# One gathered tile in forty of a graph network's edge pass fetched row by row by the sync engine and ScalarE, in a ring of five

## The chip, the cores and the metric

The kernel runs on one core of one Trainium2 chip. The metric is the device time of one execution in microseconds (us). Before the change the median of three executions is 3368.4 us.

## The reference, cut to what matters

A graph has N = 6250 nodes with 96 features and E = 206250 edges, sorted by their target node `dst`. The first part averages neighbours twice and normalizes; the second, on which nearly two thirds of the time goes, is a gated message pass over all edges and an update of the nodes.

```python
neigh1 = mean_agg(h)                      # segment_sum(x[src], dst) * inv_deg
neigh2 = mean_agg(neigh1)
x = _layernorm(x + 0.5 * neigh1 + 0.5 * neigh2)

edge_input = jnp.concatenate([x[src], edge_attr], axis=-1)        # 206250 x (96 + 32)
messages = _gelu(edge_input @ mW1 + mb1) @ mW2 + mb2
gates = jax.nn.sigmoid(_gelu(edge_input @ gW1 + gb1) @ gW2 + gb2)
aggregated = jax.ops.segment_sum(messages * gates, dst, num_segments=x.shape[0])
update = _gelu(concatenate([x, aggregated]) @ uW1 + ub1) @ uW2 + ub2
h = x + update                            # then normalized with gain ln_g and offset ln_b
out = _layernorm(x + (h - mu) * rsqrt(var + 1e-05) * ln_g + ln_b)
```

## The kernel before, in words

The kernel is written by hand, one instruction stream for each engine, and the streams are tied by semaphores. Nothing is scheduled by a tool: each engine does its work in the order in which it is written.

Its stages are these. A prologue (until about 60 us) sorts out the indices. The first count pass (until about 745 us) builds count matrices (`slabs`) and multiplies them with the node features on TensorE. The second pass (about 780 to 1180 us) loads the stored slabs back, four at a time in the buffers `slabs[0..3]`, and multiplies them with the averaged features: `spread_chunk` on TensorE and VectorE, `reload` and `load_counts` (L514) on the sync engine (SP). A short node stage (1180 to 1245 us) normalizes and computes, for each node, a row of 192 fp32 numbers (768 bytes): the node's share of the first gate layer and of the first message layer. SP stores these rows to the table `hidden_table` in HBM (L541).

The third pass goes over the edges, in 202 groups (NG) of 8 tiles of 128 edges; the last group has 4 tiles, so there are 1612 tiles. A group needs, for each edge, the row of its source node. The ring `hid` holds the rows of RING = 4 groups, place k for the groups g with g mod 4 = k. The streams do this for a group:

- GpSimd (POOL), `gather` (L653): waits for the indices (`idx_loaded[k]`, L654) and for the place to be free (`row_free[k]`, L656), then issues eight indirect DMAs (L660), each of which fetches 128 rows by 128 indices into `hid[:, k, t]`.
- TensorE, `edge_part` (L956): the edge attributes in `ea_sb` times the weights, in PSUM (L963), two groups ahead.
- VectorE, `add_node_part` (L1672): waits for the group's gathers and adds the PSUM part to `hid` in two halves (L1677), two groups ahead. Then `gate_products` (L1684, L1688, and L1624 from `match`) for the next group, `add_windows` (L1636) for this one, and `weigh` (L1695, L1698). `add_windows` ends with `row_free[k]`.
- ScalarE (ACT): Gelu over each half (L1102), two groups ahead, and the Tanh of the gate (L1107), one group ahead.
- TensorE, `sum_windows` (L944): sums the gated rows of a group into a window of 64 nodes.
- SP, `refill3` (L543): when the gathers of a group have landed, it loads the indices (L491) and the edge attributes (L495) of the group four further on.

In its order a VectorE turn for group g adds group g+2, then frees the place of group g. The epilogue (3279 to 3364 us) is the node update and its output.

Of the kernel before, what the change touches and what calls it, by code (L numbers as in the profile page):

```python
# [5 lines left out]
ALU = mybir.AluOpType  # L6
# [5 lines left out]
U32 = mybir.dt.uint32  # L12
AX_X = mybir.AxisListType.X

P = 128
# [7 lines left out]
RING = 4  # L23
# [49 lines left out]

assert NC * C == NT and (NG * GE - E) < GE and NW * W <= AW and N + WIN <= AW and NQ * QT <= NTILE
# [4 lines left out]
def bass_gnn(nc, x, src, dst, ea, w_node, w_edge, w_msg2, w_gate2, b_gate2, w_upd1x, w_upd1a, b_upd1,  # L79
# [4 lines left out]
    x3_tables = [nc.dram_tensor(f"x3_table{p}", [NP, 3 * XS], BF16, kind="Internal").ap() for p in range(2)]  # L84
    counts = nc.dram_tensor("counts", [NCC, P, NT * CW], F16, kind="Internal").ap()
# [4 lines left out]
    with ExitStack() as ctx:  # L90
# [115 lines left out]
        hot = within(at3, GT * W).rearrange("p (t w) -> p t w", t=GT)  # L206
        at4 = at3 + GT * W
# [5 lines left out]

        idx = sb("idx", [P, RING, GT], I32)
        ea_sb = sb("ea_sb", [P, RING, 2 * P])
        ext = sb("ext", [P, 2, NG])
# [6 lines left out]
        wide_slab = sb("wide_slab", [P, NT, QW], F16)  # L223
        gate_dot = sb("gate_dot", [P, GT])
# [58 lines left out]
        s_base_diag = sem("s_base_diag")  # L283
        s_base_spread = sem("s_base_spread")
        s_wide_diag = sem("s_wide_diag")
        s_wide_spread = sem("s_wide_spread")
# [4 lines left out]
        s_placed = sem("s_placed")  # L291
        s_ext = sem("s_ext")
        s_ext_turned = sem("s_ext_turned")
        s_ext_diag = sem("s_ext_diag")
        s_ext_spread = sem("s_ext_spread")
# [7 lines left out]
        s_inv = sem("s_inv")  # L303
# [21 lines left out]
        class CountPass:  # L325

            def __init__(self, name):
                self.multiplied = sem(f"{name}_multiplied")
                self.collected = sem(f"{name}_collected")
                self.placed = sem(f"{name}_placed")  # L330
                self.added = sem(f"{name}_added")
                self.part = sem(f"{name}_part")
                self.w_group = sem(f"{name}_w_group")
                self.w_key = sem(f"{name}_w_key")
                self.w_hot = sem(f"{name}_w_hot")
                self.w_built = sem(f"{name}_w_built")
                self.w_evacuated = sem(f"{name}_w_evacuated")
                self.w_summed = sem(f"{name}_w_summed")
                self.w_added = sem(f"{name}_w_added")
                self.done = sem(f"{name}_done")  # L340

        count1, count2 = CountPass("c1"), CountPass("c2")

# [33 lines left out]
        pass3 = EdgePass("p3")  # L377
        ea_loaded = [sem(f"ea_loaded{k}") for k in range(RING)]
# [65 lines left out]
        def gathered_by(g, i):  # L444

            return 16 * (GT * i + tiles_of(g))
# [34 lines left out]
        def _(sp):  # L481
# [20 lines left out]
            for k in range(RING):  # L502
                load_idx(k, k)
                load_ea(k, k)
# [33 lines left out]

            for c in range(NC):
                sp.wait_ge(node2.copied, c + 1)  # L540
                sp.dma_start(hidden_rows[:, c * C:(c + 1) * C, :], hid_nm[:, :, :]).then_inc(node2.stored, 16)  # L541

            def refill3(g, k, i):  # L543
                sp.wait_ge(pass3.gathered[k], 16 * GT * (i + 1))
                load_idx(g + RING, k)

                sp.wait_ge(pre_summed, 2 * g + 2)
                load_ea(g + RING, k)
            over_groups(sp, refill3, NG - RING)
# [31 lines left out]
        def _(pool):  # L581
# [71 lines left out]
            def gather(g, k, i):  # L653
# [5 lines left out]
                for t in range(tiles_of(g)):  # L659
# [28 lines left out]
        def _(pe):  # L688
            more = pe.alloc_register("pe_more_windows")

# [24 lines left out]
            for o in range(2 * GT):  # L715
                h, t = divmod(o, GT)
                if o == 15:

                    pe.wait_ge(s_base_diag, 1)
# [6 lines left out]
            pe.wait_ge(s_base_diag, 2)  # L726
            spread(lambda q, n_: base_spread[:, q * P:q * P + n_], s_base_spread)
            pe.wait_ge(s_wide_diag, 1)
            pe.wait_ge(s_src_kept, 6)
            spread(lambda q, n_: far_spread[q // 4][:, q % 4 * P:q % 4 * P + n_], s_wide_spread)  # L730

            def turn_ext():
                pe.wait_ge(s_ext, 1)
                for q, (way, a, b) in enumerate(ext_pieces):
                    mm = nc.tensor.transpose(slots[0:b - a, q, :], ext[:, way, a:b], ident[:, :])
                mm.then_inc(s_ext_turned, 1)

            def spread_ext():
                pe.wait_ge(s_ext_diag, 1)
# [3 lines left out]
                mm.then_inc(s_ext_spread, 1)  # L743
# [51 lines left out]
            def wide_pairs(ps):  # L795
                n = pe.value_load(any_i[0:1, 0:1], min_val=1, max_val=2)
                pe.reg_mov(more, 0)
                with pe.If(n > 1):
                    with pe.Fori(0, NQ) as g:
                        m = pe.value_load(n_group_i[0:1, bass.ds(g, 1)], min_val=1, max_val=NQW + 1)  # L800
                        with pe.If(m > 1), pe.Fori(1, m):
                            before = pe.snap(more, min_val=0, max_val=NQ * NQW)
                            pe.wait_ge(ps.w_hot, before + 1)
                            pe.wait_ge(ps.w_added, before + 1)
# [5 lines left out]
                            mm.then_inc(ps.w_built, 1)  # L810
                            pe.wait_ge(ps.w_evacuated, before + 1)
# [4 lines left out]
                            mm.then_inc(ps.w_summed, 1)  # L816
# [82 lines left out]
            pe.wait_ge(s_weights, 160)  # L899
# [37 lines left out]
            def sum_windows(ps, g, k, i, rhs_rows):  # L937

                n = pe.value_load(n_win_i[0:1, bass.ds(g, 1)], min_val=1, max_val=NW)
                pe.wait_ge(ps.gathered[k], gathered_by(g, i))  # L940
# [80 lines left out]
        def _(act):  # L1021
# [33 lines left out]
            def keep_counts(c, k, i):  # L1055
# [3 lines left out]
                if isinstance(c, int) and c == SLABS - 1:  # L1059
                    act.wait_ge(s_placed, 1)  # L1060
# [48 lines left out]

            act.wait_ge(s_half_bias, 1)  # L1110
# [10 lines left out]
            over_groups(act, group)  # L1121
# [21 lines left out]
        def _(dve):  # L1143
# [20 lines left out]
            for ps in (count1, count2):  # L1164
# [3 lines left out]
                dve.sem_inc(ps.w_added, 1)  # L1168
# [44 lines left out]
            nc.vector.tensor_reduce(tile_max[0:GLAST, full:], last_turned, AX_X, ALU.max).then_inc(s_base_diag, 1)  # L1213
# [595 lines left out]
```

## Time and profile before

| | |
|---|---|
| three executions | 3364.36, 3368.4 and 3368.66 us |
| the profiled execution | 3366.09 us, with a span of 3364.3 us from its first to its last instruction |
| GpSimd busy | 2270.4 us, 67% |
| TensorE busy | 2497.6 us, 74% |
| VectorE busy | 2074.7 us, 62% |
| ScalarE busy | 837.4 us, 25% |
| indirect gathers of the third pass, L660 | 1612, from 1245.4 to 3261.1 us |

A share of busy time is a mean over the whole span, and the stages have different limits; the third pass alone is 2016 us long. An indirect DMA is listed on GpSimd with the time in which the engine makes the transfer; the transfer itself runs on the DMA engines afterwards. For SP there is no busy time; its DMA issues stand in the timeline with the time that each issue held SP's queue.

### The profile page before, as it was taken

The page shows a single profiled execution, that of the slowest core. Times are in us where ns is not written, and L with a number is a line of the kernel's source. Part 1 is how long each engine was busy: PE and PEld are TensorE (multiplying, and loading weights), DVE is VectorE, ACT ScalarE, POOL GpSimd, SP SyncE. Part 2 cuts the span into 40 slices and gives each one's busy share as a digit, 9 for nine tenths or more (in the row PEclk, how much of TensorE's full clock was granted, in tenths as well). Part 3 has the DMA queues.
Part 4 walks back from the last instruction along what each step waited for, and adds up shares of the span by engine and source line. Part 5 has one row for each costly group of instructions (what it writes and reads, how often), then busy time and mean ns, then how long its engine had stood idle before and what let it go on. Part 6 is the DMA issues. An engine that isn't in the chain of part 4 may idle for free. (4 is left out here: it accounts for less than half of the span.)

```text
span 3364.3 us, 53382 instructions
## 1 busy us (share of the span) xinstructions
PE 2497.6 (74%) x15525; PEld 2118.3 (63%) x15526; DVE 2074.7 (62%) x4655; ACT 837.4 (25%) x1135; POOL 2270.4 (67%) x2262
## 2 busy tenths in 40 slices
PE   4999999998999956666666666666666666666665
PEld 3777777777777746666565665656656566665653
DVE  9999999985333365555555555555555555555557
ACT  4555555541000021121211212121121211212111
POOL 5666566405777527777777777777777777777755
PEclk7999999999999977777777767777677777777777
DMA  6544444417878623333333333333333333333321
GB/s 154 173 159 167 167 170 159 154 59 257 282 268 279 210 73 92 91 94 91 93 92 92 93 91 93 92 92 92 92 93 91 93 92 91 93 92 93 91 70 29
DMA packets 206842, 416.29 MB, mean 124 GB/s; under 512 B 76543, under 2 KB 158016, under 8 KB 193482
## 3 DMA queue, kind: packets, MB, share of 16 engines
q0 software_dynamic: 105024, 201.96, 23.3%
q1 hardware_dynamic: 101770, 213.75, 18.1%
q8 instruction: 23, 0.38, 0.0%
q14 instruction: 25, 0.20, 0.0%
HBM read 317.44 MB, written 98.09 MB: 124 GB/s over the span
## 5 line engine op out<-in xcount | busy, mean ns | idle before, releaser
L660 POOL DMA_INDIRECT room<-hidden_table,idx x1612 | 1525.8, 947 | 505.3 <-issue 490.8
L963 PE MATMUL psum<-w_edge_sb,ea_sb 128*128 128x192 f32 x3232 | 1000.5, 496 | 525.6 <-DVE room L1677 524.2
L963 PEld LDWEIGHTS psum<-w_edge_sb,ea_sb 128*128 128x128 f32 x3232 | 923.3, 308 | 554.3 <-DVE room L1677 538.3
L1677 DVE TENSOR_TENSOR room<-room,psum 128x768 f32<-128x768 f32 x404 | 367.5, 951 | 662.8 <-DMA room<-hidden_table,idx 652.1
L760 PE MATMUL psum<-x,room 128*128 128x291 bf16 (+1 forms) x5488 | 763.7, 288 | 6.0 <-DVE x L1467 6.0
L620 POOL DMA_INDIRECT room<-x_table,row_index x480 | 537.1, 1119 | 288.4 <-issue 157.1
L1102 ACT ACTIVATE room<-room 128x768 f32<-128x768 f32 x404 | 340.6, 843 | 1402.1 <-DVE room L1677 1397.9
L760 PEld LDWEIGHTS psum<-x,room 128*128 128x128 f16 x5488 | 533.7, 97 | 163.4 <-DVE x L1467 7.3
L944 PEld LDWEIGHTS psum<-room 128*97 128x97 f32 x3224 | 296.2, 168 | 265.5 <-issue 206.1
L944 PE MATMUL psum<-room 128*97 128x64 f32 x3224 | 319.4, 253 | 193.5 <-DVE room L1698 193.5
L1064 ACT CAST room<-psum 128x784 f16<-128x784 f32 x448 | 361.8, 812 | 338.3 <-PE psum L753 337.8
L1370 DVE TENSOR_SCALAR okey<-iota_key,key_now 128x392 f16<-128x392 f16 (+2 forms) x1344 | 386.9, 352 | 5.7 <-PE psum L753 5.5
L753 PE MATMUL psum<-okey,ol 128*128 128x392 f16 (+2 forms) x2240 | 341.4, 283 | 35.9 <-DVE okey L1370 35.3
L753 PEld LDWEIGHTS psum<-okey,ol 128*128 128x128 f16 x2240 | 200.5, 97 | 109.2 <-issue 28.5
L1363 DVE TENSOR_TENSOR ol<-iota_lo,low_now 128x768 f16<-128x768 f16 x224 | 215.5, 962 | 4.2 <-PE psum L753 4.2
L1688 DVE TENSOR_REDUCE gate_dot<-psum 128x8 f32<-128x768 f32 x202 | 193.4, 957 | 7.0
L1684 DVE TENSOR_TENSOR psum<-room,psum 128x768 f32<-128x768 f32 x202 | 193.1, 956 | 0.1
L1636 DVE TENSOR_TENSOR acc<-acc,psum 97x64 f32 x202 | 44.9, 222 | 188.0 <-issue 185.5
L1624 DVE TENSOR_TENSOR psum<-psum,local 128x512 f32<-128x512 f32 x202 | 141.3, 699 | 28.9
L1698 DVE TENSOR_TENSOR room<-psum,gate 128x512 f32<-128x512 f32 x202 | 139.7, 692 | 21.0
L1337 DVE COPY summed<-psum 128x97 f32<-128x97 f32 (+1 forms) x112 | 28.7, 256 | 191.2 <-PE psum L760 191.2
L620 POOL DMA_INDIRECT t<-x_table,row_index x96 | 104.2, 1085 | 29.2 <-issue 29.2
(206 smaller groups left out, 1156.1 us busy)
## 6 DMA issues: line engine op xcount, KB each, us to landing
counts<-room SPq DMA_DIRECT2D x52, 1568.0 KB, 5.2
room<-counts SPq DMA_DIRECT2D x52, 1568.0 KB
ea_sb<-in_ea SPq DMA_DIRECT2D x202, 128.0 KB, 2.3
room<-hidden_table,idx POOLq DMA_INDIRECT x1612
room<-x_table,row_index POOLq DMA_INDIRECT x480
hidden_table<-room SPq DMA_DIRECT2D x7, 672.0 KB, 3.5
x_table<-x SPq DMA_DIRECT2D x1, 3601.5 KB, 23.5
x_table<-x SPq DMA_DIRECT2D x7, 514.5 KB, 5.3
```

The source lines that it names most:

```text
L620: pool.indirect_dma_start(row_of(t), None, x3_tables[p], bass.IndirectOffsetOnAxis(ap=row_index[:, at:at + 1].bitcast(U32), axis=0),).then ...
L660: pool.indirect_dma_start(hid[:, k, t, 0:D2], None, hidden_table, bass.IndirectOffsetOnAxis(ap=idx[:, k, t:t + 1].bitcast(U32), axis=0),). ...
L753: mm = nc.tensor.matmul(psum[:, first + b, (a - b * BL) * NT:(e - b * BL) * NT], ol_t, okey_t[:, odd + (a - lo) * NT:odd + (e - lo) * NT], ...
L760: mm = nc.tensor.matmul(psum[0:CW, bank, 0:3 * width], slab[:, t * CW:(t + 1) * CW], x3[:, t, :, 0:width], start=(t == 0), stop=(t == NT - 1))
L944: mm = nc.tensor.matmul(win_ps, rhs_rows(k, t), hot[:, t, :], start=(t == 0), stop=(t == tiles_of(g) - 1))
L963: mm = nc.tensor.matmul(pre_ps[h][:, t, :], ea_sb[:, k, h * P:h * P + P], w_edge_sb[:, t, :], start=True, stop=True)
L1064: nc.scalar.copy(slab[:, :, q * QW:(q + 1) * QW].rearrange("p h (b l) -> p h b l", b=2), counted(2 * (q % 2))).then_inc(evacuated, 1)
L1102: nc.scalar.activation(part, part, ACT.Gelu).then_inc(hidden_done, 1)
L1363: nc.vector.tensor_tensor(ol[:, T // OLT, :, :], iota_lo[:, :].unsqueeze(1).to_broadcast([P, OLT, P]), low_now[:, k % 2, T:T + OLT].unsque ...
L1370: nc.vector.tensor_scalar(okey[:, T % HOTS, 0:n_], iota_key[:, from_:from_ + n_], key_now[:, k % 2, T:T + 1], None, ALU.is_equal).then_inc ...
L1677: nc.vector.tensor_tensor(part, part, pre_ps[h], ALU.add).then_inc(pre_added, 1)
L1688: nc.vector.tensor_reduce(gate_dot[:, :], prod_ps, AX_X, ALU.add).then_inc(gate_dotted, 1)
```

## The change

The ring gets five places (RING = 5). Of every five groups, the one in place 4 has only seven tiles fetched by GpSimd. Its tile 0 goes row by row: each of the 128 rows is a DMA of its own, 75 issued by SP and 53 by ScalarE, into `row_tile` (in the buffer `key`, which the third pass does not use). That is 40 tiles of 1612, and 5120 one-row DMAs of 768 bytes.

- **Row addresses.** The indices of these 40 tiles are loaded once, at the start, into `ea_sb`. VectorE turns them into byte offsets with two small instructions in the second pass (`spread_chunk`, chunk 1). SP stores them to HBM (`row_bytes`), and only then loads the first five `ea_sb` tiles, which had been loaded at the start. This stands in `reload`, ahead of the first load of a count slab. For every turn of five groups, SP and ScalarE load a list of 75 and of 53 offsets (`list_rows`).
- **Fetching.** `fetch_rows(q)` issues a fifth of the rows: SP 15 of them, ScalarE 11 or 10. A register load takes 8 or 7 offsets on SP, up to 6 on ScalarE. SP does it at the end of each `refill3`, ScalarE after its Tanh. The first fifth of a tile starts when VectorE has read the tile before (`row_tile_read`). Ahead of its first Gelu, ScalarE issues three fifths (33 rows).
- **Use.** For place 4 VectorE adds tile 0 from `row_tile` in an instruction of its own, after a wait for all 128 rows, and the other three tiles of that half as before.
- **Rest.** The buffer `hot` moves from `room` to `ol_all`. Some semaphores are merged (`s_diag`, `s_spread`, `WidePairs`, `s_half_bias`). The loops of the third pass run over five bodies; SP's and ScalarE's last turn is written out.

How the change moves the instructions stands at three places. First GpSimd, the last two places of a turn of the third pass. Before, with `p3_row_free` and `p3_idx_loaded` as the two waits of `gather`:

```order
L660 DMA room<-hidden_table,idx 128x192 [waits p3_idx_loaded2,p3_row_free2]
L660 DMA room<-hidden_table,idx 128x192 x7
L660 DMA room<-hidden_table,idx 128x192 [waits p3_idx_loaded3,p3_row_free3]
L660 DMA room<-hidden_table,idx 128x192 x7
L451 REGISTER_ALU
L451 COMPARE_AND_BRANCH
```

GpSimd now, the last two places of a turn of five:

```order
L733 DMA room<-hidden_table,idx 128x192 [waits p3_idx_loaded3,p3_row_free3]
L733 DMA room<-hidden_table,idx 128x192 x7
L733 DMA room<-hidden_table,idx 128x192 [waits p3_idx_loaded4,p3_row_free4]
L733 DMA room<-hidden_table,idx 128x192 x6
L482 REGISTER_ALU
L482 COMPARE_AND_BRANCH
```

Place 4 has one indirect gather less; all others have eight.

Second SP, one group of the third pass (`refill3`). Before, the two loads and their waits:

```order
L491 ISA [waits p3_gathered1]
L491 DMA idx<-in_src 128x8
L547 ISA
L495 ISA [waits pre_summed]
L495 DMA ea_sb<-in_ea 128x256
```

SP now, the body of place 3, which ends with the last fifth of the tile and the list for the next turn:

```order
L522 ISA [waits p3_gathered3]
L522 DMA idx<-in_src 128x8
L607 ISA
L526 ISA [waits pre_summed]
L526 DMA ea_sb<-in_ea 128x256
L595 TENSOR_LOAD key
L599 DMA key<-hidden_table 1x768 x8
L595 TENSOR_LOAD key
L599 DMA key<-hidden_table 1x768 x7
L578 REGISTER_ALU
L578 DMA key<-row_bytes 1x75
```

Two register loads and 15 one-row DMAs have come in behind the two loads of every group.

Third ScalarE, one group. Before, two Gelus and the Tanh:

```order
L1100 ISA
L1102 ACTIVATE room<-room 128x4x192 [waits pre_added]
L1100 REGISTER_ALU
L1102 ACTIVATE room<-room 128x4x192 [waits pre_added]
L1107 ACTIVATE gate_tanh<-gate_dot,half_b_gate 128x8 [waits gate_dotted]
```

ScalarE now, the body of place 1, which issues its last rows of a tile:

```order
L1173 ISA
L1175 ACTIVATE room<-room 128x4x192 [waits pre_added]
L1173 REGISTER_ALU
L1175 ACTIVATE room<-room 128x4x192 [waits pre_added]
L1180 ACTIVATE gate_tanh<-gate_dot,half_b_gate 128x8 [waits gate_dotted]
L1195 TENSOR_LOAD key
L1199 DMA key<-hidden_table 1x768 x6
L1195 TENSOR_LOAD key
L1199 DMA key<-hidden_table 1x768 x4
L1184 ISA
L1184 DMA key<-row_bytes 1x53
```

Two register loads and ten DMAs stand between a Tanh and the next group's Gelu.

The core of the diff (the merged semaphores are left out):

```diff
-RING = 4
+RING = 5
+TURNS = NG // RING
+SP_ROWS = [15 * q for q in range(RING + 1)]
+ACT_ROWS = [SP_ROWS[RING] + n for n in (0, 11, 22, 33, 43, 53)]
+ROWB = 2 * D * 4
...
-        hot = within(at3, GT * W).rearrange("p (t w) -> p t w", t=GT)
-        at4 = at3 + GT * W
+        hot = ol_all[:, 0:2 * GT * W].bitcast(F32).rearrange("p (t w) -> p t w", t=GT)
+        at4 = at3
+        row_tile = key[:, 0:D2]
...
-        def gathered_by(g, i):
-            return 16 * (GT * i + tiles_of(g))
+        def row_by_row(k):
+            return 1 if k == RING - 1 else 0
+        def gathered_by(g, k, i):
+            return 16 * ((GT - row_by_row(k)) * i + tiles_of(g) - row_by_row(k))
...
             for k in range(RING):
                 load_idx(k, k)
-                load_ea(k, k)
+            sp.dma_start(ea_sb[0:TURNS, :, :].rearrange("p r n -> p (r n)")[:, 0:GE].bitcast(I32),
+                         src[0:TURNS * RING, :, :].rearrange("(i k) p t -> i k (p t)", k=RING)[:, RING - 1, :])\
+                .then_inc(s_weights, 16)
...
                     sp.wait_ge(slab_stored[k], 16 * (NCC // SLABS))
+                    if c == SLABS - 1:
+                        sp.wait_ge(row_scaled, 2)
+                        sp.dma_start(row_bytes, row_byte_i).then_inc(row_kept, 16)
+                        for k_ in range(RING):
+                            load_ea(k_, k_)
                     return
...
+            def fetch_rows(q):
+                sp.nop(nofuse=True)
+                for first_row in range(SP_ROWS[q], SP_ROWS[q + 1], 8):
+                    n_rows = min(8, SP_ROWS[q + 1] - first_row)
+                    row_at = [sp.alloc_register(f"sp_row{next(row_names)}") for n in range(n_rows)]
+                    sp.load(row_at, row_list_sp[:, first_row:first_row + n_rows])
+                    for n in range(n_rows):
+                        at = sp.snap(row_at[n], donate=True, min_val=0, max_val=(NP - 1) * ROWB)
+                        p = first_row + n
+                        sp.dma_start(row_tile[p:p + 1, :].bitcast(U8), hidden_bytes[:, bass.ds(at, ROWB)])\
+                            .then_inc(row_in[q], 16)
...
+                if k == RING - 1:
+                    sp.wait_ge(row_tile_read, i + 1)
+                    sp.wait_ge(row_listed_sp, 16 * (i + 2))
+                fetch_rows((k + 1) % RING)
+                if k == RING - 2 and not isinstance(i, int):
+                    list_rows(i + 1)
...
-                for t in range(tiles_of(g)):
+                for t in range(row_by_row(k), tiles_of(g)):
                     pool.indirect_dma_start(
...
+            for q in range(3):
+                fetch_rows(q)
             act.wait_ge(s_half_bias, 1)
             gelu(0, 0)
...
                 if last < NG - 1:
                     tanh(g + 1)
+                begun = k - (RING - 3)
+                if begun < 0:
+                    if not isinstance(i, int) or i < TURNS:
+                        fetch_rows(begun + RING)
+                    if begun == -1 and not isinstance(i, int):
+                        list_rows(i + 1)
+                elif not isinstance(i, int):
+                    if begun == 0:
+                        act.wait_ge(row_tile_read, i + 1)
+                        act.wait_ge(row_listed_act, 16 * (i + 2))
+                    fetch_rows(begun)
...
+                if isinstance(c, int) and c == 1:
+                    dve.wait_ge(s_weights, 176)
+                    nc.vector.tensor_copy(row_source_f, row_sources).then_inc(row_scaled, 1)
+                    dve.wait_ge(row_scaled, 1)
+                    nc.vector.tensor_scalar(row_byte_i, row_source_f, float(ROWB), None, ALU.mult)\
+                        .then_inc(row_scaled, 1)
...
+                    t0_ = row_by_row(k) if h == 0 else 0
+                    if t0_:
+                        for q in range(RING):
+                            rows = SP_ROWS[q + 1] - SP_ROWS[q] + ACT_ROWS[q + 1] - ACT_ROWS[q]
+                            dve.wait_ge(row_in[q], 16 * rows * (i + 1))
+                        nc.vector.tensor_tensor(hid[:, k, 0, 0:D2], row_tile, pre_ps[h][:, 0, :], ALU.add)\
+                            .then_inc(row_tile_read, 1)
+                        dve.wait_ge(row_tile_read, i + 1)
```

## Rows read from the trace of the kernel before

**Rows 1.** Stages of the third pass: start:end, length, busy us of each engine (instructions), clock, DMA.

```profile
1400.00:2000.00 600.00, 393.55 (x1921) 363.25 (x1920) 326.17 (x481) 119.11 (x181) 453.75 (x481) 0.73 0.35 92
2000.00:3000.00 1000.00, 652.22 (x3201) 602.43 (x3200) 543.86 (x801) 198.48 (x301) 756.27 (x801) 0.74 0.35 92
```

**Rows 2.** Waits, 1400 to 3300 us: who waited for whom, us in total, times, longest.

```profile
ACT room L1102 <- DVE room L1677: 1307.0, 188, 7.2
DVE room L1677 <- DMA room<-hidden_table,idx: 600.5, 186, 3.5
PE psum L963 <- DVE room L1677: 475.0, 187, 2.8
POOL room L660 <- issue: 454.0, 1490, 0.3
```

**Rows 3.** Line L660: count, duration ns min/median/max, first and last start in us.

```profile
L660 POOL DMA_INDIRECT room<-hidden_table,idx x1612: 942/946/2319, 1245.4 to 3261.1; - x180
```

**Rows 4.** Timeline at 2000 us: start, duration, engine, line, [idle before <- releaser].

```profile
2004.00 0.22 DVE L1636 TENSOR_TENSOR acc<-acc,psum 97x64 f32 x1 [0.94 <-issue]
...
2005.76 0.94 POOL L660 DMA_INDIRECT room<-hidden_table,idx  x1 [0.30 <-issue]
2007.01 0.95 POOL L660 DMA_INDIRECT room<-hidden_table,idx  x1 [0.30 <-issue]
...
2008.72 1.82 DVE L1677 TENSOR_TENSOR room<-room,psum 128x768 f32<-128x768 f32 x2 [3.41 <-DMA room<-hidden_table,idx]
...
2009.71 1.71 ACT L1102 ACTIVATE room<-room 128x768 f32<-128x768 f32 x2 [7.15 <-DVE room L1677]
...
2012.44 0.30 ACT L1107 ACTIVATE gate_tanh<-gate_dot,half_b_gate 128x8 f32<-128x8 f32 x1 [1.02 <-DVE gate_dot L1688]
```

**Rows 5.** Timeline where the third pass begins, same columns.

```profile
1245.43 2.32 POOL L660 DMA_INDIRECT room<-hidden_table,idx  x1 [14.52 <-DMA hidden_table<-room]
...
1248.06 0.95 POOL L660 DMA_INDIRECT room<-hidden_table,idx  x1 [0.31 <-issue]
```

**Rows 6.** SP's issues of L491 and L495: duration ns min/median/max; then time to landing.

```profile
L491 SPq DMA_DIRECT2D idx<-in_src x202: 328/333/434, 24.1 to 3228.8; - x101
...
DMA to landing us min/median/max: 1.5/1.6/2.8
```

**Rows 7.** SP's timeline, a group of the third pass.

```profile
2008.62 0.33 SPq L491 DMA_DIRECT2D idx<-in_src  x1
...
2009.23 0.33 SPq L495 DMA_DIRECT2D ea_sb<-in_ea  x1
```

**Rows 8.** SP's timeline at the start, issues back to back.

```profile
16.77 0.28 SPq L501 DMA_DIRECT2D w_msg_sb<-in_w_msg  x1
17.09 3.25 SPq L501 DMA_DIRECT2D w_gate_sb<-in_w_gate  x1
...
24.06 0.43 SPq L491 DMA_DIRECT2D idx<-in_src  x1
24.54 0.43 SPq L495 DMA_DIRECT2D ea_sb<-in_ea  x1
...
27.38 0.43 SPq L495 DMA_DIRECT2D ea_sb<-in_ea  x1
```

**Rows 9.** VectorE's register loads of `add_windows`: duration ns min/median/max, first and last start.

```profile
L1630 DVEq TENSOR_LOAD <-n_win_i x202: 300/307/322, 1282.3 to 3276.2; - x101
...
L1631 DVEq TENSOR_LOAD <-first_i x202: 297/306/317, 1283.0 to 3276.8; - x101
```

**Rows 10.** Timeline where the second pass begins.

```profile
779.68 30.66 SPq L514 DMA_DIRECT2D room<-counts  x6
...
785.40 0.27 DVE L1349 TENSOR_TENSOR acc<-acc,psum 96x112 f32 x1 [0.61 <-issue]
...
794.49 6.22 PE L760 MATMUL psum<-x,room 128*128 128x288 bf16 x49
```

**Rows 11.** The second pass, 800 to 1150 us, columns as in Rows 1.

```profile
800.00:1150.00 350.00, 332.61 (x2680) 268.56 (x2679) 107.97 (x316) 0.00 (x0) 266.16 (x280) 1.00 0.80 276
```

**Rows 12.** DMA issues on the page: KB each, median us to landing.

```profile
counts<-room SPq DMA_DIRECT2D x52, 1568.0 KB, 5.2
```

More of the change, by code:

```diff
@@ L1 @@
+import itertools
 from contextlib import ExitStack
@@ L377, in bass_gnn @@
         pass3 = EdgePass("p3")
+        row_scaled = sem("row_scaled")
+        row_kept = sem("row_kept")
+        row_listed_sp = sem("row_listed_sp")
+        row_listed_act = sem("row_listed_act")
+        row_in = [sem(f"row_in{q}") for q in range(RING)]
+        row_tile_read = sem("row_tile_read")
         ea_loaded = [sem(f"ea_loaded{k}") for k in range(RING)]
@@ L689, in _ @@
             more = pe.alloc_register("pe_more_windows")
+            pe.reg_mov(more, 0)
             pe.wait_ge(s_pool_const, 4)
@@ L801, in wide_pairs @@
                         with pe.If(m > 1), pe.Fori(1, m):
-                            before = pe.snap(more, min_val=0, max_val=NQ * NQW)
-                            pe.wait_ge(ps.w_hot, before + 1)
-                            pe.wait_ge(ps.w_added, before + 1)
+                            before = pe.snap(more, min_val=0, max_val=2 * NQ * NQW)
+                            pe.wait_ge(wide.hot, before + 1)
+                            pe.wait_ge(wide.added, before + 1)
                             for t in range(QT):
@@ L1108, in tanh, with list_rows, fetch_rows @@
                                      scale=0.5).then_inc(gate_tanhed, 1)
+            def list_rows(i):
+                act.dma_start(row_list_act, row_bytes[bass.ds(i, 1), SP_ROWS[RING]:]).then_inc(row_listed_act, 16)
+            row_names = itertools.count()
+            def fetch_rows(q):
+                act.nop(nofuse=True)
+                for first_row in range(ACT_ROWS[q], ACT_ROWS[q + 1], 6):
+                    n_rows = min(6, ACT_ROWS[q + 1] - first_row)
+                    row_at = [act.alloc_register(f"act_row{next(row_names)}") for n in range(n_rows)]
+                    at_list = first_row - SP_ROWS[RING]
+                    act.load(row_at, row_list_act[:, at_list:at_list + n_rows])
+                    for n in range(n_rows):
+                        at = act.snap(row_at[n], donate=True, min_val=0, max_val=(NP - 1) * ROWB)
+                        p = first_row + n
+                        act.dma_start(row_tile[p:p + 1, :].bitcast(U8), hidden_bytes[:, bass.ds(at, ROWB)])\
+                            .then_inc(row_in[q], 16)
+            act.wait_ge(row_kept, 16)
+            list_rows(0)
+            act.wait_ge(node2.stored, 16 * NC)
+            act.wait_ge(row_listed_act, 16)
+            for q in range(3):
+                fetch_rows(q)
             act.wait_ge(s_half_bias, 1)
@@ L1233, in _ @@
                                                None, ALU.mult)
-            last.then_inc(s_wide_diag, 1)
+            last.then_inc(s_diag, 1)
             dve.wait_ge(s_src_kept, 6)
@@ L1298, in _ @@
             column = dve.alloc_register("dve_column")
+            dve.reg_mov(more, 0)
+            dve.reg_mov(wides, 0)
             def copy_keys(c, parity):
```

154 lines of the change are left out of this document (85 added, 69 removed).

## The prediction

> **What bounds the kernel now.** I read the stages first, then the waits of the third pass, then the engines' timeline in it. The third pass takes 2016 us of 3364. In it no compute engine is full: per microsecond TensorE is busy 0.65, VectorE 0.54, ScalarE 0.20, GpSimd 0.76, and the DMA engines 0.35 [rows 1]. The waits tell why [rows 2]: ScalarE and TensorE wait for VectorE's add L1677, VectorE waits for gathered rows, and GpSimd, which issues the gathers, waits only for "issue", 0.30 us ahead of each of its 1490 gathers there. Nobody releases GpSimd. It issues one gather after the other, from 1245.4 to 3261.1 us [rows 3], and the timeline has one every 1.25 us with no larger gap between two groups [rows 4]. So the time of the third pass is the number of gathers times the pitch. From the second gather at 1248.06 [rows 5] to the last at 3261.1 there are 1610 pitches: 2013.0 / 1610 = 1.2503 us. The last gather is still followed by the adds, sums and the epilogue, which no gather hides.
>
> **What is removed.** 40 gathers leave GpSimd: 40 x 1.2503 = **50.0 us**, all on the path, as long as whatever comes in their place keeps up. GpSimd's turn of five groups now has 39 gathers, 39 x 1.2503 = 48.8 us, where five groups took 50.0. Every step below is measured against these 48.8 us.
>
> **SP's turn.** It must issue 75 rows, 10 register loads, 5 pairs of index and attribute loads and a list. For a one-row DMA with an address from a register the trace has no row. The nearest: index loads, also with a register address, hold SP for 0.333 us at the median [rows 6]; issues back to back at the start have a pitch of (27.38 - 24.06) / 7 = 0.474 us at 0.43 held, so 0.04 us lie between two [rows 8]; that of w_msg, whose tile has 97 partitions, held it for 0.28 [rows 8]; two issues of the loop, with a wait and register work between, are 0.61 apart [rows 7]. The bounds of a row's pitch are thus 0.32 and 0.61. I take 0.333 + 0.045 = 0.38, since it is the issue with a register address, in the same stage, and no wait stands between rows. A register load takes 0.30 us [rows 9], and from one to the next with its register work is 0.7 (1282.3 to 1283.0 in the same rows); I take 0.35, as no register work follows. A pair of loads is 0.61 + 0.38 + 0.1 for the wait = 1.1. The turn: 75 x 0.38 = 28.5, 10 x 0.35 = 3.5, 5 x 1.1 = 5.5, list 0.5, together 38.0 us, 10.8 less than 48.8. With 0.474 for a row and 0.7 for a load it is 35.6 + 7.0 + 5.5 + 0.5 = 48.6, just inside.
>
> A register load has a price in the Trainium skill, "DMA: Bandwidth & Descriptors", Latency and other measured facts: a floor of about 600 ns for `tensor_load`. By that floor, called an estimate, the ten loads of a turn would be 6.0 us and not 3.5. The trace does not agree, at 0.30 us, and its duration is used.
>
> SP also runs in a circle: the first fifth starts only when VectorE has read the last tile. That takes one pair out (after the last landing, ahead of the read) and puts a landing in, 1.6 us [rows 6], and VectorE's step, about 0.6: 38.0 - 1.1 + 2.2 = 39.1 us. Without the rows this circle is 10.6 us, so it reaches 48.8 at a pitch of (48.8 - 10.6) / 75 = 0.51 us.
>
> **ScalarE's turn.** Per group 1.71 for the Gelus, then a wait of 1.02 and 0.30 for the Tanh [rows 4], 3.0 in all, 15.2 in a turn. The rows: 53 x 0.38 = 20.1, 10 loads 3.5, list 0.5. Together 39.3 of 48.8; with the dearer prices 15.2 + 25.1 + 7.0 + 0.5 = 47.8. It also has room.
>
> **The rows come late once in a turn, and the fifth place covers it.** After place 3 has landed, SP needs 1.1 + 0.7 + 15 x 0.38 = 7.5 us and 1.6 to land: 9.1. ScalarE ends its Tanh 4.0 us after VectorE's add begins (2008.72 to 2012.74 [rows 4]), needs 0.7 + 10 x 0.38 = 4.5 and 1.6: 10.1. The seven gathers of place 4 land 7 x 1.25 = 8.75 us after place 3. VectorE then starts 1.4 us late. It idles 3.41 us ahead of every add [rows 4], so it is on time again one group later. GpSimd would feel it only through `row_free`. L1636 at 2004.00 frees the place of the group that starts at 2007.01 [rows 4] (gather 608: 1248.06 + 607 x 1.2503 = 2007.0), so with four places the slack is 2.8 us; with five it is a group more, 12.8. If this cover were gone, each late row would cost its lateness minus 2.8 per turn, nothing at 1.4 us and 40 x 2 = 80 us at 4.8. VectorE's extra instruction (an eighth of L1677's work and its start, some 0.3 us in a turn) lies in the same idle time.
>
> **The start of the pass.** ScalarE's 33 rows and 6 loads ahead of its first Gelu are 33 x 0.38 + 6 x 0.35 = 14.6 us, from about 1245.4 to 1260, up to 1265 with the dearer prices. The first group is then late by up to 6 us. Its place is wanted again only by group 5, 50 us on. Cost 0. The list loads go out before the last rows of `hidden_table` have landed and are covered.
>
> **The second pass.** SP used to issue the first slab load at 779.68 [rows 10]. Now it waits for VectorE's two instructions after chunk 1, whose add ends at 785.67 [rows 10]; with some 0.8 us for these and six issues ahead at 0.38, the slab load goes out at about 788.8. A slab lands 5.2 us after its issue when stored [rows 12]; the five attribute tiles ahead of it are 0.64 MB, 2.3 us at the stage's 276 GB/s [rows 11]. It lands at about 796.3, and TensorE wants it at 794.49 [rows 10]. TensorE is 95% busy there [rows 11], so what it loses stays lost: **+2 us**, between 0 (a load faster than the store) and 5. Merged semaphores, the place of `hot`, and two fewer issues at the start have no price; the start is covered by SP's wait until its next issue.
>
> **Sum.** 3366.1 (the profiled execution, 2.3 below the median of the runs) - 50.0 + 2.0 = 3318.1, I say **3318 us**.
>
> **The rivals.**
> *SP's row pitch is too long (slower).* Place: the circle of SP from one read of the row tile to the next. Price: 75 x pitch + 10.6 against 48.8. It takes the whole gain away at 50.0, a pitch of 0.525 us, and above that the kernel is slower. At 0.61 the circle is 56.4: 40 x 7.6 = 304 us more, 3622 us. Against it: the held times of small loads lie at 0.28 to 0.43 us [rows 6, 8]. For it: one issue of a small weight (w_gate) held SP for 3.25 us behind larger loads [rows 8], so a full queue can hold the engine, and 5120 small DMAs are new.
> *SP and ScalarE hold each other up while they issue (slower).* In the trace only SP issues such DMAs, so no row shows two at once. If SP stands still while ScalarE issues a row, for all of the 0.333 us, SP's circle is 39.1 + 53 x 0.333 = 56.7 us, 7.9 over, and the time is 3318 + 40 x 7.9 = 3634 us. The gain is eaten from 0.18 us per row and gone from 0.21. Against it: in the trace an issue takes the same 0.333 us whatever its size, from 4 KB of indices to 128 KB of attributes [rows 6, 7], which looks like the engine's own work and not like a generator's.
> The rule behind this rival is in the Trainium skill, "Perfetto Trace Analysis", DMA Instruction — HWDGE (DVE, Sync): the block that generates descriptors is shared by two sequencers and locked by one for as long as it generates. No run here shows it so far.
> *No difference.* The gathers themselves get slower with 5120 DMAs beside them. The gain is gone if a gather's pitch rises by 50 / 1572 = 0.032 us, 2.5%: 3368 us. Against it: GpSimd's issue is 942 ns at the least and 946 at the median [rows 3], beside VectorE's and SP's work, and the DMA engines are 35% busy [rows 1].
>
> **How the numbers follow.** Forecast 0.70. SP's pitch too long 0.12, of which 0.04 land between the forecast and no change. The two issuers in each other's way 0.13, of which 0.02 are still faster. No difference 0.05. Faster by over 0.2%: 0.70 + 0.04 + 0.02 = 0.76; within 0.2%, about what a measurement of this kernel can tell from no change: 0.05; slower: 0.08 + 0.11 = 0.19. The forecast's own range is 3309 to 3330: the second pass gives -2 to +3, executions differ by 4, and a few late rows may reach GpSimd. The range that leaves out the slower cases goes up over the partial gains and no change: 3309 to 3380.
>
> **What would show it.** GpSimd: 1572 gathers of L733 at 1.25 us, no wait for `row_free` or indices, the third pass 1966 us. SP: one-row DMAs at 0.38, and idle time in each turn; if there is none, the first rival holds. ScalarE and SP: issues longer where both issue, if the second does. VectorE: a wait for the row tile in every fifth group, 1 to 3 us. TensorE: a gap of some 2 us before the fifth chunk of the second pass. I am wrong if a row's pitch is over 0.51 us, or if GpSimd waits at all.

## The result, and the profile after

The changed kernel takes **3376.03 us** (median of 15 runs, 3371.19 to 3381.91) against 3368.66 us for the kernel before (15 runs, 3364.36 to 3372.08): a ratio of 1.0022, with a 95% interval of 1.0014 to 1.003. The forecast was 3318 us. The profiled execution, at 3371.44 us one of the shortest of the 15, has a span of 3369.6 us, 5.3 more than before; the sums below are of spans.

The third pass did what was forecast, so the loss lies elsewhere. First three lines of the changed kernel, as in [rows 3]: the gathers, and SP's stores and loads of the count slabs.

```profile
L733 POOL DMA_INDIRECT room<-hidden_table,idx x1572: 942/946/3127, 1298.1 to 3264.5; - x197
...
L543 SPq DMA_DIRECT2D counts<-room x52: 332/332/354, 64.4 to 754.7; - x52
...
L547 SPq DMA_DIRECT2D room<-counts x52: 327/333/353, 844.8 to 1208.5; - x52
```

And the stores in the kernel before:

```profile
L510 SPq DMA_DIRECT2D counts<-room x52: 332/332/354, 63.8 to 699.0; - x52
```

From the first gather to the last it was 2015.7 us [rows 3] and is 1966.4: 49.3 us gained. But the first gather starts at 1298.1 instead of 1245.4 us: 52.7 us lost, before a single row is fetched. The last count slab is stored at 754.7 instead of 699.0, so all of that arises in the first count pass. From the last gather to the end it is 105.1 us, and was 103.2: +1.9. Together -49.3 + 52.7 + 1.9 = +5.3 us, the difference of the two spans.

What is different in the count pass? VectorE's waits in it (60 to 760 us) in the changed kernel:

```profile
DVE ol L1476 <- issue: 43.7, 11, 4.1
DVE acc L1462 <- issue: 12.9, 28, 1.0
```

The same view before:

```profile
DVE acc L1349 <- issue: 6.9, 20, 0.5
...
DVE ol L1363 <- PE psum L753: 4.2, 12, 0.4
```

The count loop has 12 turns. In eleven of them VectorE now stands for about 4 us ahead of L1476 with nothing to wait for ("issue"). Here is one such place in the timeline, first the changed kernel, then the kernel before:

```profile
151.74 0.96 DVE L1476 TENSOR_TENSOR ol<-iota_lo,low_now 128x768 f16<-128x768 f16 x1 [3.89 <-issue]
...
152.99 0.92 PE L827 MATMUL psum<-okey,ol 128*128 128x392 f16 x5 [2.41 <-DVE okey L1483]
...
153.94 0.81 ACT L1137 CAST room<-psum 128x784 f16<-128x784 f32 x1 [3.59 <-PE psum L827]
```

```profile
148.87 0.96 DVE L1363 TENSOR_TENSOR ol<-iota_lo,low_now 128x768 f16<-128x768 f16 x1 [0.39 <-PE psum L753]
```

TensorE and ScalarE run dry behind VectorE. The queue list says what VectorE is short of. DMA queues in 60 to 745 us (packets, MB, share), changed kernel:

```profile
q14 instruction: 62, 0.51, 0.3%
```

The kernel before:

```profile
q14 instruction: 10, 0.08, 0.0%
```

52 packets more, 0.43 MB, or some 39 KB for each of eleven turns: VectorE's instructions are fetched again in each turn. The trace's instruction records say where the gap lies: in all eleven turns it stands directly behind the `COMPARE_BRANCH` that closes the loop. They also place the loop. A turn of it has 321 instructions, and VectorE has run 254 before the first turn in the kernel before, 256 in the changed one. The two more are register moves, which stood behind the loop and which the merging of the wide-pair semaphores put ahead of it:

```diff
+            dve.reg_mov(more, 0)
+            dve.reg_mov(wides, 0)
...
-                dve.reg_mov(more, 0)
-                dve.reg_mov(wides, 0)
```

The start values of semaphores are as many as before: the fifth place has one more, the merged `w_added` one fewer. The compiled file has four more entries at its very start, which leave no record in the trace; with them it is six, the number of which the expectations below speak. Their "some 340 instructions" for the loop are 321. Not one instruction inside the loop has to change for this.

A rule of the Trainium skill bears on it ("Runtime: NRT & Kernel Launch", Instruction fetch mechanics): an engine holds two blocks of 256 instructions, and a taken branch to a target outside them waits for a DMA. The gap behind the loop's branch agrees with it. By that rule, as an estimate, a loop of 321 stays resident if it begins within the first 2 x 256 - 321 = 191 places of a block, and is fetched again in every turn if it begins in the other 65.

### The profile page after: what moved, and what is told of

Read it like the earlier page. It is cut to its first block and busy times, and to the rows that moved or that the text cites. A ratio compares the mean times of both kernels' runs of the same rounds, so it can differ in the third digit from the quotient of the medians.

```text
span 3369.6 us, 64896 instructions
## 1 busy us (share of the span) xinstructions
PE 2450.3 (73%) x15525; PEld 2070.0 (61%) x15526; DVE 2086.3 (62%) x4697; ACT 828.3 (25%) x1135; POOL 2215.3 (66%) x2222
## 5 line engine op out<-in xcount | busy, mean ns | idle before, releaser
L733 POOL DMA_INDIRECT room<-hidden_table,idx x1572 | 1488.3, 947 | 492.7 <-issue 491.8
L1036 PE MATMUL psum<-w_edge_sb,ea_sb 128*128 128x192 f32 x3232 | 921.9, 466 | 480.2 <-DVE room L1804 478.5
L1036 PEld LDWEIGHTS psum<-w_edge_sb,ea_sb 128*128 128x128 f32 x3232 | 851.9, 288 | 504.1 <-DVE room L1804 487.3
L693 POOL DMA_INDIRECT room<-x_table,row_index x480 | 525.4, 1094 | 355.6 <-PE psum L854 193.6
L1804 DVE TENSOR_TENSOR room<-room,psum 128x768 f32<-128x768 f32 (+1 forms) x404 | 359.2, 930 | 408.6 <-DMA room<-hidden_table,idx 395.4
L1017 PE MATMUL psum<-ol,room 128*97 128x64 f32 x3224 | 337.7, 261 | 256.4 <-DVE ol L1825 255.9
L1017 PEld LDWEIGHTS psum<-ol,room 128*97 128x97 f32 x3224 | 313.8, 176 | 322.9 <-issue 277.5
L827 PE MATMUL psum<-okey,ol 128*128 128x392 f16 (+2 forms) x2240 | 350.7, 287 | 62.0 <-DVE okey L1483 61.0
L1476 DVE TENSOR_TENSOR ol<-iota_lo,low_now 128x768 f16<-128x768 f16 x224 | 215.3, 961 | 44.1 <-issue 43.7
L1825 DVE TENSOR_TENSOR ol<-psum,gate 128x512 f32<-128x512 f32 x202 | 139.7, 692 | 21.0
L1800 DVE TENSOR_TENSOR room<-key,psum 128x192 f32<-128x192 f32 x40 | 14.2, 354 | 197.9 <-DMA key<-hidden_table 197.9
```

The costliest lines, as they stand in the source:

```text
L693: pool.indirect_dma_start(row_of(t), None, x3_tables[p], bass.IndirectOffsetOnAxis(ap=row_index[:, at:at + 1].bitcast(U32), axis=0),).then ...
L733: pool.indirect_dma_start(hid[:, k, t, 0:D2], None, hidden_table, bass.IndirectOffsetOnAxis(ap=idx[:, k, t:t + 1].bitcast(U32), axis=0),). ...
L827: mm = nc.tensor.matmul(psum[:, first + b, (a - b * BL) * NT:(e - b * BL) * NT], ol_t, okey_t[:, odd + (a - lo) * NT:odd + (e - lo) * NT], ...
L1017: mm = nc.tensor.matmul(win_ps, rhs_rows(k, t), hot[:, t, :], start=(t == 0), stop=(t == tiles_of(g) - 1))
L1036: mm = nc.tensor.matmul(pre_ps[h][:, t, :], ea_sb[:, k, h * P:h * P + P], w_edge_sb[:, t, :], start=True, stop=True)
L1476: nc.vector.tensor_tensor(ol[:, T // OLT, :, :], iota_lo[:, :].unsqueeze(1).to_broadcast([P, OLT, P]), low_now[:, k % 2, T:T + OLT].unsque ...
```

## The experiments

### e1: seven instructions fewer ahead of the loop

The start values of seven semaphores of the third pass are given by SP instead of VectorE. 249 instructions of VectorE then stand ahead of its count loop, five fewer than in the kernel before.

```diff
+            for free in (*pass3.row_free, pass3.window_added, pass3.more_added):
+                sp.sem_inc(free, 1)
             sp.wait_ge(s_meta, 1)
...
-            for free in (*pass3.row_free, pass3.window_added, pass3.more_added):
-                dve.sem_inc(free, 1)
             dve.sem_inc(hot_used, HOTS)
```

> The kernel after, with the start values of seven semaphores of the third pass (row_free of five places, window_added, more_added) given by SP instead of VectorE, so that VectorE's instructions before the count loop are seven fewer and the loop (some 340 instructions) begins where it began before the change. Theory (fetch): the 55 us lost in the first pass are VectorE waiting for its own instructions once per turn of the count loop, because the loop's place in the instruction stream moved by six. Then the first pass is back at 745 us, the third keeps its 1966 us, and the time is 3376 - 55 = 3321 us. Rival (rest of the change): the loss comes from the merged semaphores or from the loads that were moved; then it stays at 3376 us.

Measured: 3317.22 us (3315.72 to 3317.55) against 3364.18 for the kernel before on the same chip, ratio 0.9863 (0.9847 to 0.9879). This is the change without its loss, 47.0 us faster than the kernel before. Its gathers, and its instruction packets in 60 to 745 us:

```profile
L735 POOL DMA_INDIRECT room<-hidden_table,idx x1572: 942/946/2247, 1244.6 to 3210.2; - x197
```

```profile
q14 instruction: 10, 0.08, 0.0%
```

The first gather is back at 1244.6 us, and the pass takes 1965.6.

### e2: ninety instructions more ahead of the loop

```diff
             column = dve.alloc_register("dve_column")
+            for _ in range(90):
+                dve.sem_inc(pad, 1)
```

> The kernel after, with 90 more one-step instructions (increments of a semaphore nobody waits for) on VectorE ahead of the count loop. Theory (fetch, by place): a loop that lies in two blocks of the stream again is fast, though there is more code before it: 3376 - 55 + 5 for the added instructions = 3326 us, first pass without the 3.9 us gaps. Rival (fetch, by amount: more code ahead is slower) and the rival that the fetch is not the cause: 3376 us or up to 5 more.

Measured: 3317.8 us (3316.34 to 3318.53), ratio 0.9867 (0.9851 to 0.9883), without the 5 us that were expected for the added instructions, and with 10 packets in the window:

```profile
q14 instruction: 10, 0.08, 0.0%
```

More instructions help as well as fewer do. So it is not their number that costs, nor which semaphores they touch, but the place at which the loop begins (here 346 instructions stand ahead of it).

### e3, e5, e6: six, one and three instructions more in the kernel before

```diff
             column = dve.alloc_register("dve_column")
+            for _ in range(6):
+                dve.sem_inc(pad, 1)
```

> The kernel before, with six such instructions more on VectorE ahead of the count loop, and nothing else. Theory (fetch): the loop moves to where the kernel after has it, and the first pass loses 55 us: 3368.7 + 55 = 3424 us. Rival (rest of the change): within 1 us of 3369.

Measured: 3415.98 us (3415.22 to 3416.81), ratio 1.0157 (1.014 to 1.0174): 51.8 us lost without the change, by six increments of a semaphore that nobody reads. Its gathers and VectorE's largest wait in the count pass:

```profile
L661 POOL DMA_INDIRECT room<-hidden_table,idx x1612: 942/946/1841, 1298.1 to 3312.4; - x180
```

```profile
DVE ol L1366 <- issue: 36.3, 11, 3.5
```

The first gather starts at 1298.1 us, exactly where the changed kernel has it.

> The kernel before with one such instruction more on VectorE ahead of the count loop. Theory (the count loop must lie within a fixed number of fetched blocks, so there is one step at one place): the time is either 3364 (still inside) or 3416 us (one instruction over the edge), nothing between. Rival (the loss grows with each instruction ahead): about 3364 + 52/6 = 3373 us.

Measured, a single execution: 3415.99 us, at a granted clock of 0.819. One instruction costs 50.6 us against the 3365.36 of the kernel before on that chip. The instruction packets and VectorE's wait:

```profile
q14 instruction: 62, 0.51, 0.3%
```

```profile
DVE ol L1366 <- issue: 44.9, 11, 4.2
```

> The same with three more. Theory: again 3364 or 3416 us, and 3416 if one more was already 3416. Rival: about 3390 us.

Measured, a single execution: 3422.29 us, at a granted clock of 0.817 and again with 62 packets. With 1, 3 and 6 instructions the loss is 51, 57 and 52 us: a step, not a slope. With 249, 254 and 346 instructions ahead of the loop there was no loss; with 255, 256, 257 and 260 there was. That fits the rule quoted above: by it the 65 bad places would be 255 to 319. The stretch from 261 to 345 was not tried, and where the blocks begin is inferred from these runs, not read. Whether the four entries without a record take up places is open; counting them moves the kernels with five places by four and leaves every one on its side.

### e4: the ring of five without the rows

e1 with all 1612 tiles fetched by GpSimd and no one-row DMA.

```diff
-            return 1 if k == RING - 1 else 0
+            return 0
...
-                fetch_rows((k + 1) % RING)
...
-            for q in range(3):
-                fetch_rows(q)
```

> e1_starts_on_sp with the ring of five but with all 1612 tiles fetched by GpSimd, no one-row DMAs. Theory: the rows are worth 40 gathers at 1.2503 us, 50 us, so this is 50 us slower than e1, 3371 us if e1 is 3321, and the third pass is 2016 us long. Rival (the fifth place itself shortens the pass): less than 50 us slower than e1.

Measured: 3361.75 us (3359.38 to 3364.26, 10 runs), ratio 0.9994 (0.9984 to 1.0004), so the fifth place alone brings nothing that can be told from zero. Its gathers, and SP's index loads:

```profile
L725 POOL DMA_INDIRECT room<-hidden_table,idx x1612: 942/946/1877, 1243.3 to 3257.5; - x180
```

```profile
L522 SPq DMA_DIRECT2D idx<-in_src x202: 327/333/433, 23.8 to 3215.1; - x101
```

The pass takes 2014.2 us, 48.6 more than in e1 and 1.5 less than before the change. In the whole e4 is 44.5 us slower than e1 and not 50, mostly since in e1 105.6 us follow the last gather and here 101.6.

### e7: each place given back one group later

e1, but VectorE frees the place of the group before. The late rows are left as they are; the slack that the fifth place gives is gone.

```diff
-            for free in (*pass3.row_free, pass3.window_added, pass3.more_added):
+            for free in (*pass3.row_free[:RING - 1], pass3.window_added, pass3.more_added):
...
-                dve.sem_inc(ps.row_free[k], 1)
+                dve.sem_inc(ps.row_free[(k - 1) % RING], 1)
```

> e1_starts_on_sp with every place of the ring given free one group later (when the next group's window has been added), which takes away the slack that the fifth place gives. Theory (the rows are late by some 4.8 us in every turn, and the fifth place covers it; four places have 2.8 us of slack): GpSimd waits for row_free once in a turn, 1 to 2 us, so 40 to 80 us more than e1, 3357 to 3397 us. Rival (the late rows would be harmless with four places too): within 3 us of e1, 3317 us.

Measured: 3362.35 us (3360.41 to 3365.3, 10 runs), ratio 0.9993 (0.9983 to 1.0003), 45.1 us over e1: nearly the whole gain. GpSimd's gathers, and the waits in 1400 to 3200 us:

```profile
L735 POOL DMA_INDIRECT room<-hidden_table,idx x1572: 941/947/2803, 1241.2 to 3255.2; - x197
```

```profile
POOL room L735 <- issue: 469.4, 1404, 1.9
...
DVE room L1800 <- DMA key<-hidden_table: 178.2, 36, 5.4
```

GpSimd now has idle times of up to 1.9 us ahead of a gather (0.3 in e1), once in each of the 40 turns. The pass is 2014.0 instead of 1965.6 us: 48.4 us over 40 late tiles, 1.2 us each. One of them, from the tile's read to the gather that had to wait:

```profile
2046.66 0.35 DVE L1800 TENSOR_TENSOR room<-key,psum 128x192 f32<-128x192 f32 x1 [4.98 <-DMA key<-hidden_table]
...
2053.31 0.95 POOL L735 DMA_INDIRECT room<-hidden_table,idx  x1 [1.43 <-issue]
```

The increment of `row_free` for which it waited stands at 2052.5 in the trace's records, so 0.8 us pass from the freeing of the place to the gather.

### e8: the list of row addresses behind the slab loads

e1, with the store of `row_bytes` and the first five `ea_sb` loads moved behind the last load of a count slab.

```diff
-                    if c == SLABS - 1:
-                        sp.wait_ge(row_scaled, 2)
-                        sp.dma_start(row_bytes, row_byte_i).then_inc(row_kept, 16)
-                        for k_ in range(RING):
-                            load_ea(k_, k_)
...
                 load_counts(c - SLABS, k)
+                if isinstance(c, int) and c == NCC - 1:
+                    sp.wait_ge(row_scaled, 2)
+                    sp.dma_start(row_bytes, row_byte_i).then_inc(row_kept, 16)
+                    for k_ in range(RING):
+                        load_ea(k_, k_)
```

> e1_starts_on_sp with the store of the row offsets and the five attribute loads moved behind the last slab load of the second pass. Theory (the stage is bound by TensorE, so its gap of 3.3 us before the fifth chunk is a loss that stays): 3 to 4 us faster than e1, 3314 us. Rival (the stage makes the gap good, or other things set its end): within 1 us of e1, 3317 us.

Measured: 3317.34 us (3316.59 to 3318.48), ratio 0.9856 (0.984 to 0.9873), and e1 is at 3317.22. Against the kernel before on its own chip e8 gains 48.0 us and e1 47.0, which their intervals do not tell apart. The wait and the last full chunk of the second pass, e1 and then e8:

```profile
799.51 7.88 PE L836 MATMUL psum<-x,room 128*128 128x288 bf16 x49 [3.31 <-DMA room<-counts]
...
1172.72 6.22 PE L836 MATMUL psum<-x,room 128*128 128x288 bf16 x49
```

```profile
797.07 6.22 PE L836 MATMUL psum<-x,room 128*128 128x288 bf16 x49
...
1173.44 6.22 PE L836 MATMUL psum<-x,room 128*128 128x288 bf16 x49
```

Without TensorE's wait the last full chunk starts no earlier (1173.44 against 1172.72), so the wait of 3.3 us costs nothing at the stage's end. TensorE's other waits show what makes up for it, in 780 to 1240 us, e1 and then e8:

```profile
PE psum L856 <- DMA t<-x_table,row_index: 5.5, 9, 1.0
```

```profile
PE psum L856 <- DMA t<-x_table,row_index: 9.2, 10, 1.1
```

The stage also multiplies rows that GpSimd gathers from `x_table`. Where TensorE comes to them earlier, it waits 3.7 us longer for them.

## Why the prediction was wrong

**The step that failed** is "Merged semaphores, the place of `hot`, and two fewer issues at the start have no price". It weighed these edits by what they do, at nothing, and never looked at where they stand. With the merged semaphores two register moves came ahead of VectorE's count loop, and the loop, which had just stayed resident, no longer did: +52.7 us at the first gather. e1 takes seven instructions away ahead of it and gets 3317.22 us; e5 adds a single one to the kernel before and loses 50.6 us, e3 adds six and loses 51.8; e2 shows that the place counts and not the number. None of my rivals had this in it, and the statement of what would make me wrong, a pitch of over 0.51 us or a waiting GpSimd, named two things that both did not happen.

**What is removed: right.** 40 x 1.2503 = 50.0 us and a pass of 1966 us were forecast. It took 1966.4 us, and 1965.6 in e1. GpSimd waited for no place and no indices; its longest idle time ahead of a gather in 1400 to 3250 us is 0.3:

```profile
POOL room L733 <- issue: 450.3, 1477, 0.3
...
DVE room L1800 <- DMA key<-hidden_table: 187.4, 38, 6.0
```

The rival that gathers get slower fell with that.

**SP's turn: it held, with about 1 us left and not 9.7, after two errors of opposite sign.** The lines of the changed kernel (count, ns min/median/max), SP's and ScalarE's, and SP's wait in 1400 to 3200 us:

```profile
L599 SPq DMA_DIRECT2D key<-hidden_table x3000: 227/228/330, 1298.0 to 3249.3; - x188
L595 SPq TENSOR_LOAD <-key x400: 692/1728/1973, 1297.1 to 3245.6; - x134
L1199 ACTq DMA_DIRECT2D key<-hidden_table x2120: 213/214/535, 1298.2 to 3253.4; - x193
L1195 ACTq TENSOR_LOAD <-key x400: 820/1402/1612, 1297.2 to 3251.0; - x134
L522 SPq DMA_DIRECT2D idx<-in_src x202: 356/362/433, 24.2 to 3223.8; - x101
SPq L614 <- DVE room L1800: 48.1, 37, 1.7
```

A row holds SP for 0.228 us. Eight of them in a row take 2.56 us (the row at 2047.34 below), a pitch of (2.56 - 0.23) / 7 = 0.33 and not 0.38: 25.0 us a turn, 3.5 less than forecast. A register load was put at 0.35 from [rows 9], where one register is loaded. Those of SP fill eight or seven and take 1.73 us at the median, ScalarE's with six to four 1.40. SP's 400 loads take 586 us together, 14.7 us a turn, where 3.5 had been forecast. That is 11.2 more, and with the 3.5 us that the rows gave back the circle of 39.1 us becomes one of 46.8.

The loads are not alike. Two of SP's, both of eight values, 9 us apart:

```profile
L595 SPq TENSOR_LOAD <-key x1: 701/701/701, 2036.5 to 2036.5; - x1
```

```profile
L595 SPq TENSOR_LOAD <-key x1: 1943/1943/1943, 2045.3 to 2045.3; - x1
```

The first reads from the beginning of SP's list, the second from its byte 60. Over all turns (medians) eight values take 0.70 and 0.73 us from bytes 0 and 240 of the list, and 1.86 to 1.87 from bytes 60, 120 and 180; seven values take 1.20 from bytes 32 and 272, and 1.73 to 1.75 from 92, 152 and 212. On ScalarE six values take 0.93 us from byte 0 and 1.51 to 1.52 elsewhere, five 0.83 from byte 112 and 1.40 elsewhere, and the four-value loads, from bytes 156 and 196, 1.19. The six short ones of the twenty are those that start at a multiple of 16 bytes. No run moved the lists, so that it is the start which decides is not tested.

SP's one wait in a turn of 48.8 us is that for the read of the row tile, 48.1 / 37 = 1.3 us. Most of it is the landing and the reading, which the forecast's circle also holds. What was really left is the time by which SP's last row comes ahead of ScalarE's, 0.9 us at the median of the 40 turns (0.7 in the lines below). The dearer end of the forecast, 48.6, was the nearer one. The first rival, SP's circle too long, thus came within about 1 us of happening, through the register loads and not through the rows' pitch.

The Trainium skill ("Runtime: NRT & Kernel Launch", Instruction fetch mechanics) puts a register load at about 200 ns a register. The loads from other bytes than a multiple of 16 are near it, at 0.23 to 0.30 us a value; those of eight values from a multiple of 16 are not, at 0.09. By the floor of "DMA: Bandwidth & Descriptors" in the Trainium skill (Latency and other measured facts), with which I weighed the 0.30 us, the ten loads would be 6.0 us, an estimate; the rows show 14.7.

**The rows come late: the mechanism was right, the size was not.** The last gather of a group and VectorE's add for it (2021.65 and 2024.37), then SP's and ScalarE's issues, the last gather of the group in place 4 and VectorE's read of the row tile:

```profile
2021.65 0.94 POOL L733 DMA_INDIRECT room<-hidden_table,idx  x1 [0.30 <-issue]
...
2024.37 1.82 DVE L1804 TENSOR_TENSOR room<-room,psum 128x768 f32<-128x768 f32 x2 [3.11 <-DMA room<-hidden_table,idx]
...
2027.54 6.10 SPq L599 DMA_DIRECT2D key<-hidden_table  x15
...
2029.70 4.65 ACTq L1199 DMA_DIRECT2D key<-hidden_table  x10
...
2030.40 0.95 POOL L733 DMA_INDIRECT room<-hidden_table,idx  x1 [0.30 <-issue]
...
2035.94 0.35 DVE L1800 TENSOR_TENSOR room<-key,psum 128x192 f32<-128x192 f32 x1 [4.79 <-DMA key<-hidden_table]
...
2047.34 2.56 SPq L599 DMA_DIRECT2D key<-hidden_table  x8
```

Both engines end their last rows at about the same time, at 2033.6 and 2034.35, and VectorE adds the tile 1.6 us after that. It waits 187.4 / 38 = 4.9 us a turn, but that is not the lateness, since it idles some 3 us ahead of every add. An ordinary add begins 2.8 us after the start of its group's last gather, the read of the late tile 5.75 us after it (medians of the trace; 2.7 and 5.5 in these lines). So the tile is 2.9 us late and not 1.4. The rest is ScalarE's: from the end of its Tanh (2028.39) to its last row it needs 6.0 us where 4.5 were forecast, for its two register loads take 2.7 us and not 0.7.

That the fifth place covers this was forecast, and e7 shows it. The price for a missing cover was put at the lateness minus 2.8 us. At 2.9 us that is 0.1 a turn, and e7 measured 1.2. The forecast left out the 0.8 us from the freeing of a place to the gather that waits for it (e7), and had VectorE's extra work, 0.2 us in this trace, in idle time that is no longer there. With both it is 1.1. The 4.8 us in e7's expectation are VectorE's whole wait, not the lateness.

**The two issuers in each other's way: next to nothing.** The index load holds SP for 0.362 us at the median where ScalarE issues too, and for 0.333 in e4, where it doesn't: 0.03 us an issue, where the rival began to count at 0.18. SP's own rows stand between its loads too, so even that need not be ScalarE's doing. The one-row DMAs of SP take 0.228 us at the median and 0.227 at the least, so most of them are not held up at all.

**The second pass: the wait came, the loss did not.** TensorE waited where it was forecast to, 4.2 us in the changed kernel:

```profile
854.47 7.58 PE L834 MATMUL psum<-x,room 128*128 128x288 bf16 x49 [4.18 <-DMA room<-counts]
```

But "what it loses stays lost" does not hold (e8): without this wait TensorE waits as much longer for the gathers from `x_table`. A busy share of 95% did not mean that every wait of that engine reaches the stage's end.

**The end of the kernel** has some 2 to 3 us more behind the last gather where rows are fetched (104.4 to 106.2 in the five kernels with rows) than where they are not (101.6 to 103.2 in the five without). The late tile near the end would explain it, but no run tells this apart; it stays open.

The second pass's +2 that did not come and these 2 that had not been forecast cancel, which is why e1 comes so near the forecast: it gains 47.0 us over the kernel before on its chip, where 48.0 had been forecast. That closeness is partly luck, and that of the two times, 3317.22 and 3318 us, more so: on e1's chip the kernel before took 3364.18 us, 4.5 less than the 3368.66 of the result.

## What to carry to other kernels

Count the instructions of every long loop on every engine and those that stand ahead of it in that engine's stream. Here a single instruction more, far ahead of the loop, cost 50 us, and padding it or moving start values to another engine brought back as much as the change itself was worth. When a change costs time in a stage that it does not touch, look at idle time put down to "issue" once a turn of a loop, and at the packets of the instruction queues. Price a register load by its registers, not by a load of one, and look at the byte where it starts. And read how late something is against the event that it was to meet, not from the whole wait of the engine that needs it.

## What was not expected of the hardware

- A loop of 321 instructions on VectorE ran free of fetches with 249, 254 or 346 instructions ahead of it (10 instruction packets in 60 to 745 us), and was fetched again in each turn with 255, 256, 257 or 260 ahead of it (62 packets, 3.5 to 4.2 us of idle time at the longest behind the branch of each of eleven turns, 51 to 57 us in all).
- A register load of eight values took 0.70 us on SP where its list started at a multiple of 16 bytes and 1.86 us where it did not, against 0.30 us for one value on VectorE. Every one of the twenty loads of a turn fits this; no run tried it by itself.
- 5120 one-row DMAs beside the gathers changed neither the gather's issue time (946 ns before and after) nor its pitch, and each held its engine for only 0.21 to 0.23 us.
